# An mLSTM and RWKV block on one core: decays on two DMA queues, one query copy moved, and the skip and gate applied inside the GpSimd norm

### What does this kernel compute?

```python
xn  = layernorm(x)                       # then the branch's own layernorm
x_t = xn @ W_up_l.T + b_up_l;  r_t = xn @ W_up_r.T + b_up_r
x_c = silu(causal_conv_feat(x_t, conv_w, conv_b))
x_skip = x_c @ W_skip.T + b_skip
q, k, v = ...                            # from x_c, x_c, x_t; 8 heads of 64
i_pre, f_pre = ...                       # soft-capped gates, one per head
o = sigmoid(x_t @ W_o.T + b_o)
# per step: m = max(f + m, i); ie = exp(i - m); fe = exp(f - m + m_old)
#           c = fe*c + ie*v k^T; n = fe*n + ie*k; h = (c q) / max(n.q, 1)
h   = o * hs
hn  = layernorm(h per head) * mh_g + mh_b
out = (hn + x_skip) * silu(r_t)
y   = x + (out @ W_down.T + b_down + x) + ffn(xn)
```

### What was edited?

On the sync queue, the two issues that spread g_all now stand between the spreads of dec for tile 0 and tile 1; the store of the row that they read is issued by ScalarE's queue, behind its exponentials. ScalarE copies the second pair of query heads (q, 1) before these exponentials and not after them. VectorE no longer multiplies the skip by the gate (gate_skip), and GpSimd no longer multiplies the gate by the norm's gain (gain). norm in its place ends with three steps where it had two: times mh_g, plus the skip, times the gate; it has five steps of 128 x 512 in all.

```diff
@@ -691,16 +689,14 @@
                     for j in range(2):
                         rows = rows_dram[0][j:H:2, c * T:(c + 1) * T]
                         sp.dma_start(dec[c][:, j], rows.partition_broadcast(T)).then_inc(m_spread[c], 16)
-                sp.wait_ge(exp_rows_ready, 2 * n + 2)
-                if not first:
-                    sp.wait_ge(g_spread, 32 * n)
-                sp.dma_start(rows_dram[1], row_g[:]).then_inc(g_saved, 16)
-                sp.wait_ge(g_saved, 16 * (n + 1))
-                if not first:
-                    sp.wait_ge(q_dec_ready, 2 * n)
-                for j in range(2):
-                    p = slice(HD * j, HD * (j + 1))
-                    sp.dma_start(g_all[p], rows_dram[1][j:H:2, :].partition_broadcast(HD)).then_inc(g_spread, 16)
+                    if c == 0:
+                        sp.wait_ge(g_saved, 16 * (n + 1))
+                        if not first:
+                            sp.wait_ge(q_dec_ready, 2 * n)
+                        for j in range(2):
+                            p = slice(HD * j, HD * (j + 1))
+                            sp.dma_start(g_all[p], rows_dram[1][j:H:2, :].partition_broadcast(HD)
+                                         ).then_inc(g_spread, 16)
 
             def body(b, last):
                 for h in range(2):
@@ -1077,6 +1073,10 @@
                     act.wait_ge(cols_ready, n)
                 nc.scalar.activation(rows_aw[32:32 + H, :], row_f[:], ACT.Exp).then_inc(exp_rows_ready, 1)
                 nc.scalar.activation(row_g[:], row_i[:], ACT.Exp).then_inc(exp_rows_ready, 1)
+                act.wait_ge(exp_rows_ready, 2 * n + 2)
+                if kind != "first":
+                    act.wait_ge(g_spread, 32 * n)
+                act.dma_start(rows_dram[1], row_g[:]).then_inc(g_saved, 16)
 
             def front_heads(kind, b, r, use, j):
 
@@ -1092,8 +1092,8 @@
                 front_gates_low(kind, b, r, n)
                 front_gates(kind, b, r)
                 front_heads(kind, b, r, "q", 0)
+                front_heads(kind, b, r, "q", 1)
                 front_exps(kind, b, r, n)
-                front_heads(kind, b, r, "q", 1)
                 front_heads(kind, b, r, "k", 0)
 
             def gt_copy(kind, b, h, c):
@@ -1159,7 +1159,7 @@
 
         @block.gpsimd
         def _(pool):
-            TILE_STEPS = 11
+            TILE_STEPS = 12
 
             def front_base(kind, n, h):
 
@@ -1188,11 +1188,6 @@
                 d = dec[c][:].rearrange("p j i t -> p (j i) t")
                 nc.gpsimd.affine_select(out=d, in_=d, compare_op=ALU.is_ge, fill=0.0, base=0,
                                         pattern=[[0, H], [1, T]], channel_multiplier=-1).then_inc(masked, 1)
-
-            def gain(b, h, c):
-
-                pool.wait_ge(skip_gated, tile_of(b, h, c) + 1)
-                nc.gpsimd.tensor_tensor(sr[c][:], sr[c][:], mhg_all[:], ALU.mult).then_inc(gain_ready, 1)
 
             def norm_scale(b, h, c):
 
@@ -1231,9 +1226,9 @@
                 link(nc.gpsimd.tensor_tensor(hid[c][:], hid[c][:], mean.unsqueeze(2).to_broadcast(bc), ALU.subtract))
                 link(nc.gpsimd.tensor_tensor(hid[c][:], hid[c][:], rstd.unsqueeze(2).to_broadcast(bc), ALU.mult))
                 flat = hid[c][:].rearrange("p h d -> p (h d)")
-                pool.wait_ge(gain_ready, tile_of(b, h, c) + 1)
-                link(nc.gpsimd.tensor_tensor(flat, flat, sr[c][:], ALU.mult))
-                nc.gpsimd.tensor_tensor(flat, flat, sk[c][:], ALU.add).then_inc(out_ready[c], 1)
+                link(nc.gpsimd.tensor_tensor(flat, flat, mhg_all[:], ALU.mult))
+                link(nc.gpsimd.tensor_tensor(flat, flat, sk[c][:], ALU.add))
+                nc.gpsimd.tensor_tensor(flat, flat, sr[c][:], ALU.mult).then_inc(out_ready[c], 1)
                 assert k[0] == TILE_STEPS
 
             def front_first():
@@ -1250,12 +1245,10 @@
                     if front:
                         front_scale(pool, n + 1)
                     mask(b, h, 1)
-                    gain(b, h, 0)
                     scaled = norm_scale(b, h, 0)
                     norm(b, h, 0, *scaled)
                     if front:
                         front_base(kind, n + 1, (h + 1) % 2)
-                    gain(b, h, 1)
                     norm(b, h, 1, *norm_scale(b, h, 1))
                     if front:
                         front_add(kind, b, h + 1, (h + 1) % 2)
@@ -1438,10 +1431,6 @@
 
                 bank, emptied = filled(kind, b, ("skip", h, c))
                 nc.vector.tensor_tensor(sk[c][:], bank, bs_all[:], ALU.add).then_inc(emptied, 1)
-
-            def gate_skip(b, h, c):
-
-                nc.vector.tensor_tensor(sk[c][:], sk[c][:], sr[c][:], ALU.mult).then_inc(skip_gated, 1)
 
             def q_decayed(kind, b, h, c):
 
@@ -1551,7 +1540,6 @@
                             v_copy(kind, b, h, 0)
                             silu_r(b, h, 0)
                             k_weighted(kind, b, h, 0)
-                            gate_skip(b, h, 0)
                         else:
                             silu_r(b, h, 1)
                             weigh_scores(b, h, 1)
@@ -1565,7 +1553,6 @@
                             if front:
                                 mix_low(n + 1, 0)
                                 mix_low(n + 1, 1)
-                            gate_skip(b, h, 1)
                         if c == 0:
                             update_state(b, h, 0)
                         head_stats(b, h, c)
```

More of the change, by code:

```diff
@@ L638, in mlstm_rwkv_block @@
         mh_stats_ready = sem("mh_stats_ready")
-        skip_gated = sem("skip_gated")
-        gain_ready = sem("gain_ready")
         out_ready = [sem(f"out_ready{c}") for c in range(2)]
```

### What does the profiler show before the change?

One profiled execution on the slowest core, in us unless ns is written; L12 is line 12 of the kernel. 1 busy time (PEld: TensorE's weight loads), 2 busy tenths in 40 slices (PEclk: granted clock), 3 DMA queues, 4 the chain that ended last, 5 costly groups with the idle time before them and its releaser, 6 DMA issues.

```text
span 1680.3 us, 37020 instructions
## 1 busy us (share of the span) xinstructions
PE 1636.9 (97%) x12792; PEld 1458.7 (87%) x12792; DVE 1264.2 (75%) x2833; ACT 754.0 (45%) x1793; POOL 1030.5 (61%) x1506
## 2 busy tenths in 40 slices
PE   7899999999999999999999999999999999999996
PEld 5788888988889888888988889898888998888995
DVE  4587777787777787777787777788777778777774
ACT  3444345444445444444544444534444544434541
POOL 6175656675656666556666565666565667565665
PEclk9999999999999999999999999999999999999998
DMA  7101111101111101111101111101111110111110
GB/s 235 33 23 48 44 51 50 35 25 47 44 50 50 38 22 50 47 44 50 50 14 45 47 44 50 51 26 34 47 44 50 50 35 25 47 44 51 51 31 22
DMA packets 112396, 77.61 MB, mean 46 GB/s; under 512 B 7904, under 2 KB 108640, under 8 KB 112368
## 3 DMA queue, kind: packets, MB, share of 16 engines
q1 hardware_dynamic: 109904, 77.26, 16.0%
q10 hardware_dynamic: 2464, 0.01, 0.1%
HBM read 68.33 MB, written 8.91 MB: 46 GB/s over the span
## 4 chain that ended last, share of the span: by engine, by line
PE 81%; DVE 9%; issue 4%; DMA 1%; ACT 1%; POOL 1%; SPq 0%; POOLq 0%; ACTq 0%; DVEq 0%
PE ring L751 13%; PE ring L753 11%; PE ring L752 11%; PE ring L829 9%; PE ring L831 8%; PE ring L830 8%; PE num_ps L874 5%; PE sc_ps L845 4%; PE num_ps L867 3%; PE ring L854 2%; DVE mixed_lo L1338 2%; PE ring L745 2%; PE sc_ps L884 2%; DVE mixed L1327 2%; PE ring L895 1%
## 5 line engine op out<-in xcount | busy, mean ns | idle before, releaser
L1120 ACT ACTIVATE k_w<-sr 128x512 f32<-128x512 f32 x64 | 40.2, 629 | 325.7 <-DVE sr L1429 325.7
L1195 POOL TENSOR_TENSOR sr<-sr,mhg_all 128x512 f32<-128x512 f32 x64 | 82.1, 1283 | 147.7 <-DVE sk L1444 147.7
L1189 POOL TENSOR_SCALAR_AFFINE_SELECT dec<-dec 128x1024 f32<-128x1024 f32 x64 | 70.5, 1102 | 153.2 <-ACT dec L1112 153.1
L1112 ACT ACTIVATE dec<-dec,cols_aw 128x128 f32<-128x128 f32 x512 | 153.2, 395 | 0.0
L751 PE MATMUL ring<-xc_hi,wk_hi 128*128 128x256 f32 x512 | 148.0, 289 | 0.0
L753 PE MATMUL ring<-xc_hi,wq_lo 128*128 128x256 f32 x512 | 144.9, 283 | 0.0
L752 PE MATMUL ring<-xc_lo,wk_hi 128*128 128x256 f32 x512 | 144.8, 283 | 0.0
L751 PE MATMUL ring<-xc_hi,wq_hi 128*128 128x256 f32 x512 | 144.8, 283 | 0.0
L752 PE MATMUL ring<-xc_lo,wq_hi 128*128 128x256 f32 x512 | 144.8, 283 | 0.0
L753 PE MATMUL ring<-xc_hi,wk_lo 128*128 128x256 f32 x512 | 144.7, 283 | 0.0
L1181 POOL TENSOR_TENSOR base<-base,xa 128x512 f32<-128x512 f32 x32 | 41.5, 1297 | 152.1 <-DVE xa L1409 152.1
(11 more groups left out here) (246 smaller groups left out, 5654.1 us busy)
## 6 DMA issues: line engine op xcount, KB each, us to landing
dec<-row_scratch SPq DMA_DIRECT2D x128, 256.0 KB, 4.1
g_all<-row_scratch SPq DMA_DIRECT2D x64, 256.0 KB, 3.9
xin<-in_L_attn_x_dram SPq DMA_DIRECT2D x32, 256.0 KB, 2.7
out_dram<-base SPq DMA_DIRECT2D x64, 128.0 KB, 1.9
stage<-in_L_attn_W_q_dram SPq DMA_DIRECT2D x1, 1024.0 KB, 7.3
stage<-in_L_attn_W_k_dram SPq DMA_DIRECT2D x1, 1024.0 KB, 9.9
stage<-in_L_attn_W_v_dram SPq DMA_DIRECT2D x1, 1024.0 KB, 6.7
stage<-in_L_attn_W_o_dram SPq DMA_DIRECT2D x1, 1024.0 KB, 8.9
```

The lines of the kernel that those rows point to most:

```text
L1112: ins = nc.scalar.activation(dec[c][:, j, i, :], dec[c][:, j, i, :], ACT.Exp, scale=-1.0, bias=cols_aw[:, c, hd:hd + 1])
L1189: nc.gpsimd.affine_select(out=d, in_=d, compare_op=ALU.is_ge, fill=0.0, base=0, pattern=[[0, H], [1, T]], channel_multiplier=-1).then_inc( ...
L1195: nc.gpsimd.tensor_tensor(sr[c][:], sr[c][:], mhg_all[:], ALU.mult).then_inc(gain_ready, 1)
```

### What were the times without the change?

| what | value |
|---|---|
| runs | 1681.54 us median (1680.63 to 1681.85) |
| profiled execution: own time, span | 1682.08 us, 1680.3 us |
| granted TensorE clock, mean | 0.993 |
| PE busy | 1636.9 us (97%) |
| VectorE (DVE) busy | 1264.2 us (75%) |
| GpSimd (POOL) busy | 1030.5 us (61%) |
| ScalarE (ACT) busy | 754.0 us (45%) |
| chain of waits, by engine | PE 81%, DVE 9%, issue 4%, DMA 1%, ACT 1%, POOL 1% |
| DMA issues: dec, g_all, from issue to landing | 128 at 4.1 us, 64 at 3.9 us |

### Faster or slower?

New time over old: 0.986, so faster.

The changed kernel takes 1657.93 us (median of 4 runs, 1657.33 to 1659.67) against 1681.14 us measured beside it: the ratio is 0.986, with a 95% interval of 0.9845 to 0.9874. It is faster by 23 us, 1.4%.

A forecast was written before the change was run, and what follows sets the result against it. TensorE, busy for 97% of the span, was taken to set the time, so only shortening its few stalls could pay. 1681.5 - 9 - 1 + 1 = 1672.5, with a little likely lost again: 1673 us, range 1664 to 1682.

The forecast's parts named there:

- the tail: End of the kernel, charged with GpSimd's added norm step: 0 to +1 us, entered as +1 in the sum.
- The step that failed in its mechanism: Halves h = 0: norm's fifth step of 1.28 us delays the base adds, lengthening mixed_lo; net gain put at zero.
- The stall at the first down projection: Half end: TensorE waits for kact, 12.3 us in 15 places; removing VectorE's 0.68 us skip gating returns roughly 9 us.
- The other 16 halves: First down projection in halves h = 0: at most 0.25 us each to give, put at zero.
- The state decay of tile 0: VectorE beside GpSimd's gain step, 1.31 us: without that step, statistics and norm start up to 0.8 us sooner.
- The earlier query copy: ScalarE, ahead of the exponentials: frees the last key product's bank a little sooner, 0 to 2 us, 1 in the sum.
- The DMA part: Second queue: g_all earlier, second tile's decays about 2 us later; TensorE waits for neither, so no term in the sum.
- The fifth GpSimd step: norm on GpSimd, ahead of the base adds: 1.28 us more, a later base add lengthening mixed_lo in halves h = 0.
- The strongest way to the other side: mixed_lo grows 1.3 us in 16 halves, kact 0.7 us later: 11 us lost against 8 won, 1685 us; slower 0.11.

### Why was the prediction off?

The prediction was 1673 us, in a range from 1664 to 1682, and faster; the kernel takes 1657.93. The direction held. The gain was 23 us where 8.5 were forecast, and the time lies below the range.

The main cause of the measured time is that two stalls of TensorE in the half end are gone. The one at the first down projection gave back 18.1 us: 13.0 in the 15 halves h = 1, where 9 were forecast, and 5.1 in the 16 halves h = 0, where nothing was. The one at the last key product, which needs the PSUM bank that ScalarE's second query copy empties, gave back 6.3 us, where 1 stood in the sum. The places that got slower took 1.2 us of it back, where the sum had 1 us for the tail. So the miss of 15 us is made up of three terms that were too small, by about 4, 5 and 5 us.

The step that failed in its mechanism is the one that put the halves h = 0 at zero: GpSimd's fifth norm step was to make the base adds later, these were to lengthen mixed_lo (VectorE's two steps for the low part of the feed-forward's input), and that was to eat what the missing multiply gives back. The runs showed the base adds only 0.15 us later against TensorE's work, and mixed_lo at 1.72 us for two, before and after.

The parts do not act alone. With the skip and gate part alone the kernel took 1695 us, with the earlier query copy alone 1680, with the DMA part alone 1695. The skip and gate part is the largest: on top of the other two it brings 15.4 us (1673.3 to 1657.9). Without the query copy the kernel stops at the last key product (1707 us), without the DMA part at the numerators (1715.5 us).

- The stall at the first down projection was read rightly: it goes back from ScalarE's relu of kact to VectorE's unbroken run of work. Taking out the 0.68 us that gates the skip was to give 0.6 us in each of 15 halves. These halves gave back 0.87 us each. With VectorE's multiply kept and only GpSimd's gain step folded away, on top of the other two parts, 0.18 us of it came at this place, though not in the kernel's time (1673.6 us against 1673.3); taking the multiply away too brought the other 0.67. The conv silu that ran beside the gain step fell from 1.64 to 1.27 us.
- The other 16 halves, put at zero, gave back 0.32 us each at that place. The state decay of tile 0 fell from 1.31 to 0.42 us, as predicted, so that norm started about 1.5 us sooner, and its fifth step was made up for but for 0.15 us. These halves lost 0.05 us at the conv product and 0.09 at the numerators.
- The earlier query copy was put at 0 to 2 us: the right place, and a term sized too low. The stall it clears was 0.2 us in all 31 halves, 6.3 us. The idle time printed for it was 5.0 us, on the weight loads; the busy row of the matmuls had hidden the rest.
- The DMA part was put at nothing, since TensorE waited neither for g_all nor for the second tile's decays. For the whole change that held. But it holds because of the DMA part: with the other two parts and without it the kernel takes 1715.5 us, 58 us more, because TensorE then arrives at the numerators before g_all does, and the clock falls behind some of these waits. By itself the part costs 13 us, as its issue stands ahead of the query copy on ScalarE.
- The fifth GpSimd step was charged to mixed_lo. Its price was real and lay elsewhere: in the gate rows of VectorE in front of the exponentials, where an 8 x 256 subtraction took 1.34 us for 0.41 in the halves h = 1, and a step on one of the rows 1.38 us for 0.86 in the halves h = 0. With the skip and gate part alone the last key product came later by 27 us in sum. The earlier query copy takes these rows off TensorE's path; they are as long in the changed kernel.
- The strongest way to the other side, 1685 us with mixed_lo 1.3 us longer, did not come about.

What the kernels tried do not settle is how far the 15.7 us between the kernel with the multiply kept and the changed one lie in the loop: the aligned matmuls show 13 us there (0.67 us in 15 halves and 0.21 in 16), and the rest lies ahead of it and behind it. Open too is what decides whether the clock falls behind a wait at the numerators.

### What carries over to other kernels?

When the bounding engine waits a little in several places of a loop, ask of each part of a change which stall comes next once this one is gone; a part that shows no gain in the trace of before may be what keeps another's. On an engine that works in order, a short copy for which TensorE waits belongs ahead of a step that waits for a long chain elsewhere. When a step is added to an engine, follow its end against the work of the bounding engine before charging it: here a step of 1.28 us made the work behind it 0.15 us later. Two traces with the same matmuls can be laid side by side product by product: that shows stalls of 0.2 us that the busy row hides.

### What did the hardware show that I had not expected?

A wait of 0.91 us could be followed by a fall of the clock: in the kernel without the DMA part TensorE ran thin matmuls (64 to 128 rows, 65 columns), was idle for 0.91 us, and the 7.5 us behind had a granted clock of 0.56. It is not the length alone: 13 of the 31 waits at that place were followed by such a stretch, and one of 1.21 us there was not (1.00 behind it). At the last key product, behind matmuls of 256 columns and four transposes, waits of up to 1.1 us with the skip and gate part alone left the mean clock at 0.991, and waits of up to 1.6 us with the DMA part added left it at 0.992.

VectorE instructions on only 8 partitions were held up by a GpSimd step on 128 partitions about as much as large ones: 0.41 us became 1.34 for 8 x 256, and 0.42 became 1.31 for the 128 x 260 of the state decay.
